# Three periods of distances, from the start of the edge stage to the end of the attention sums

## What was changed

The functions of the distances (`load_distances`, `distances`, `turn_distances`, `square_distances`, `guess_distance_roots`, `gelus`, `sum_distances`, `norm_distances`), their tiles and their semaphores move ahead of the stage "first", and take the engine as an argument. Each engine's list for "first" now ends with its part of periods 0, 1 and 2 (`FORE`), ahead of the barrier. The edge stage's loops start at turn 0; what stood in turns -3 to -1 beside the distances is written ahead of the loop. The work tiles in `XT` move to its end. `linear` and `rows_made`, which count PE's two milestones of a turn, are now `lins_made` and `turns_made`, since they count on from one stage to the next. `number_tail`, a small calculation of DVE on where the last unfinished node lies, gets one more condition: two instructions on 128 by 1.

```diff
+        def strip(n):
+            return XT[:, EP - (n + 1) * COLS:EP - n * COLS].rearrange("p (r f) -> p r f", f=F)
+        def D(n):
+            return XT[:, EP - (n % 4 + 1) * COLS:EP - (n % 4) * COLS]
...
+        FORE = [Period(Unit(0, k)) for k in range(-LEAD, 0)]
...
@@ stage "first", SP @@
                 slots(PAIRS, 5, slot)
+                for p in FORE:
+                    load_distances(sp, p)
                 for b in range(2):
                     sp.wait_ge(stored[b], 32 * ((PAIRS + 1 - b) // 2))
@@ PE @@
                 slots(PAIRS, 5, slot)
+                for p in FORE:
+                    distances(pe, p).then_inc(lins_made, 1)
+                    turn_distances(pe, p).then_inc(turns_made, 1)
@@ ACT @@
                 slots(PAIRS, 5, slot)
+                for p in FORE:
+                    square_distances(act, p)
+                    guess_distance_roots(act, p)
+                    gelus(act, p)
@@ DVE @@
                 slots(PAIRS, 5, slot)
+                for p in FORE:
+                    sum_distances(dve, p)
+                    norm_distances(dve, p)
...
@@ stage "second", SP @@
-                slots(STEPS, 3, slot, LEAD)
+                slots(STEPS, 3, slot)
@@ PE @@
-                    if u.off == -LEAD:
-                        count_tail()
...
-                    if u.off == -1:
-                        turn_lead()
...
-                slots(STEPS, 0, slot, LEAD)
+                count_tail()
+                turn_lead()
+                turn(Unit(0, 0))
+                slots(STEPS, 0, slot)
@@ ACT @@
-                slots(STEPS, 1, slot, LEAD)
+                copy(Unit(0, 0))
+                slots(STEPS, 1, slot)
@@ DVE @@
-                    if u.off == -LEAD:
-                        prepare()
-                    if u.off == 0:
-                        number_tail()
-                        start_targets()
...
-                slots(STEPS, 1, slot, LEAD)
+                prepare()
+                number_tail()
+                start_targets()
+                slots(STEPS, 1, slot)
```

More of the change, by code:

```diff
@@ new lines, in distances @@
+        def distances(pe, p):
+            atleast(pe, d_made, p.n)
+            if p.new():
+                pe.wait_ge(ea_in[p.n % 2], 16 * (2 * (p.n // 2) + 1 + len(sides(p.n))))
+                for j in range(4):
+                    c = slice(j * 128, (j + 1) * 128)
+                    last = nc.tensor.matmul(pX[0][:, c], ea[p.n % 2][:, c], Wd1[:, :], start=True, stop=True)
+            if p.old():
+                nc.tensor.matmul(pX[1][:, :], ones[:, :], b2parts[:, :, :].rearrange("k j m -> k (j m)"),
+                                 start=True, stop=False)
+                for j in range(4):
+                    c = slice(j * 128, (j + 1) * 128)
+                    last = nc.tensor.matmul(pX[1][:, c], d1[:, c], Wd2[:, :], start=False, stop=(j == 3))
+            return last
@@ new lines, in turn_distances, with square_distances @@
+        def turn_distances(pe, p):
+            pe.wait_ge(d_normed, p.n + 1)
+            for k in range(2):
+                for j in range(4):
+                    if (p.new(), p.old())[k]:
+                        last = nc.tensor.transpose(pX[k][:, j * 128:(j + 1) * 128],
+                                                   nrm[k][:, 2 * j:2 * j + 2, :].rearrange("p r f -> p (r f)"), ident)
+            return last
+        def square_distances(act, p):
+            act.wait_ge(lins_made, p.n + 1)
+            atleast(act, d_summed, p.n)
+            for k in range(2):
+                if (p.new(), p.old())[k]:
+                    last = nc.scalar.activation(d_sq[k][:, :, :], by_rows(pX[k]), ACT.Square, scale=F ** -0.5)
+            last.then_inc(d_squared, 1)
@@ new lines, in gelus @@
+        def gelus(act, p):
+            act.wait_ge(turns_made, p.n + 1)
+            if p.new():
+                last = nc.scalar.activation(d1[:, :], pX[0][:, :], ACT.Gelu, bias=c128("b1"), scale=c128("g1"))
+            if p.old():
+                last = nc.scalar.activation(D(p.n - 1), pX[1][:, :], ACT.Gelu, bias=c128("b2"), scale=c128("g2"))
+            last.then_inc(d_made, 1)
+            act.add_instruction(mybir.InstLoadActFuncSet(
+                name=nc.get_next_instruction_name(), engine=mybir.EngineType.Activation, act_func_set_id=EXP_AND_LN))
@@ L1519, in values @@
                     nc.tensor.matmul(pW[:, :], ident, D(u.off), start=False, stop=True)
[L1521 to L1543, removed]
                 def falls(u):
@@ L1588, in slot @@
                     if p.valid():
-                        last = turn_distances(p)
+                        last = turn_distances(pe, p)
                     if u.valid(STEPS):
```

182 lines of the change are left out of this document (83 added, 99 removed).

## What the kernel has to compute

```python
# first layer: attention over 4 heads, projection, ELU, residual, layer norm
x = _layernorm(x + _L0_gnn_ref(x, edge_index, edge_attr_16, ...), axis=-1)
# second layer
d = gelu(layer_norm(hood_coords @ Wd1 + bd1, g1, b1))     # (25000, 64), the "distances"
d = gelu(layer_norm(d @ Wd2 + bd2, g2, b2))
w1, w2, w3 = features @ W1, features @ W2, features @ W3
logits = w1[target] - w2[source] + d
e = exp(logits - segment_max(logits, target)[target])
a = e / segment_sum(e, target)[target]
out = segment_sum(a * (w3[source] + d), target)
x = _layernorm(x + out, axis=-1)
```

## Baseline

| what | before |
|---|---|
| median of 3 runs | 1679.94 us (1673.39, 1681.29, 1679.94) |
| the profiled execution | 1682.82 us, of which the trace's span is 1680.9 us |
| busy share of the span: PE, DVE, ACT, POOL | 71%, 76%, 51%, 62% |
| stage "first" | 718.4 to 1076.2 us |
| stage "second" | 1076.2 us to the end |
| turns -3, -2, -1 of it (periods 0 to 2 alone) | 1076.2 to 1114.2 us |
| turns 0 to 24 | from 1114.2 us, about 22 us each |

### Profiler output for the unedited kernel

How to read it: one execution, slowest core, us unless ns; L and a number is a source line. 1 busy time by engine, 2 the same in 40 slices (tenths; PEclk the granted TensorE clock), 3 DMA queues, 4 the chain that set the end, 5 groups by cost and what they waited for, 6 DMA issues and landing times. The chain is left out here.

```text
span 1680.9 us, 19947 instructions
## 1 busy us (share of the span) xinstructions
PE 1199.9 (71%) x5229; PEld 753.8 (45%) x5253; DVE 1273.6 (76%) x2492; ACT 852.7 (51%) x1806; POOL 1037.9 (62%) x1043
## 2 busy tenths in 40 slices
PE   5888888888888830089999985267777766667762
PEld 4666665665665610024444443144444444444431
DVE  2999999999999959859999996146666666666673
ACT  1878877877878820024444441144444444444441
POOL 2777777777777700004777677554777777777755
PEclk9999999999999965579999996568887778888786
DMA  2556556665556540011222121022222222223210
GB/s 83 164 182 194 182 179 197 192 191 186 182 181 202 155 145 0 3 27 34 59 53 59 52 57 46 14 57 53 64 65 55 59 62 67 67 67 93 54 39 22
DMA packets 162060, 161.41 MB, mean 96 GB/s; under 512 B 82994, under 2 KB 99681, under 8 KB 161948
## 3 DMA queue, kind: packets, MB, share of 16 engines
q1 hardware_dynamic: 130300, 130.40, 25.0%
q0 software_dynamic: 31648, 29.74, 8.2%
HBM read 66.78 MB, written 82.77 MB: 89 GB/s over the span
## 5 line engine op out<-in xcount | busy, mean ns | idle before, releaser
L465 POOL DMA_INDIRECT dense_pairs<-in_x_dram,gix x392 | 405.1, 1033 | 181.6 <-issue 125.8
L1437 POOL DMA_INDIRECT out_dram<-second_orow,last_rows x196 | 207.3, 1058 | 105.8 <-issue 56.1
L1431 POOL DMA_INDIRECT second_sources<-x_table,gix x196 | 205.6, 1049 | 70.8 <-issue 59.5
L1011 POOL DMA_INDIRECT x_table<-first_xr,first_stage x200 | 205.3, 1026 | 54.3 <-issue 51.7
L491 PE MATMUL twin<-AC,dense_hb 128*128 128x256 f32 x784 | 194.2, 391 | 60.0 <-DVE dense_hb L643 60.0
L491 PEld LDWEIGHTS twin<-AC,dense_hb 128*128 128x128 f32 x784 | 142.0, 191 | 89.7 <-DVE dense_hb L643 74.1
L1005 POOL COPY first_stage<-first_rows 128x4 int32<-128x4 int32 x50 | 10.1, 201 | 210.9 <-POOLq L718 131.4
L483 PE MATMUL bank<-dense_xT,Mblk 128*128 128x512 f32 x196 | 107.0, 628 | 11.4 <-ACT dense_xT L579 11.4
L499 PE MATMUL bank<-prm,dense_xT 128*128 128x128 f32 x784 | 106.3, 278 | 5.4 <-DVE dense_yc L687 2.2
L1058 PE MATMUL twin<-first_zb,Mhead 128*128 128x512 f32 x200 | 109.7, 634 | 0.1
L1527 PE MATMUL twin<-Wd,second_ea 7*128 7x128 f32 x200 | 49.4, 422 | 75.6 <-ACT XT L1667 74.8
(11 more groups left out here) (337 smaller groups left out, 3171.0 us busy)
## 6 DMA issues: line engine op xcount, KB each, us to landing
dense_rows<-in_x_dram SPq DMA_DIRECT2D x98, 256.0 KB, 3.5
x_table<-dense_xr SPq DMA_DIRECT2D x98, 256.0 KB
out_dram<-dense_orow SPq DMA_DIRECT2D x98, 256.0 KB
XT<-dense_turned SPq DMA_DIRECT2D x50, 256.0 KB, 2.6
target_rows<-first_xr SPq DMA_DIRECT2D x50, 128.0 KB, 2.5
dense_pairs<-in_x_dram,gix POOLq DMA_INDIRECT x392
second_targets<-target_rows SPq DMA_DIRECT2D x49, 128.0 KB, 2.5
first_mask<-mask_rows SPq DMA_DIRECT2D x50, 64.0 KB
```

The lines of the kernel that those rows point to most:

```text
L465: pool.indirect_dma_start(out=pairs[b][:, j % 4, F * (j // 4):F * (j // 4) + F], out_offset=None, in_=x, in_offset=bass.IndirectOffsetOnAx ...
L1011: pool.indirect_dma_start(out=x1, out_offset=bass.IndirectOffsetOnAxis(ap=stage[b][:, 4 * s + j:4 * s + j + 1], axis=0), in_=xr[b][:, 2 * ...
L1431: pool.indirect_dma_start(out=sources[u.off % 3][:, j, F * s:F * s + F], out_offset=None, in_=x1, in_offset=bass.IndirectOffsetOnAxis(ap=g ...
L1437: pool.indirect_dma_start(out=out, out_offset=bass.IndirectOffsetOnAxis(ap=last_rows[:, at:at + 1], axis=0), in_=orow[u.off % 4][:, 2 * j ...
```

## Measured

Run time went down by 0.92%.

| kernel | medians of runs on the same chip, us | ratio, 95% interval |
|---|---|---|
| changed, first comparison | 1664.57 against 1680.62 | 0.9908, 0.9883 to 0.9933 |
| changed, second comparison | 1666.74 against 1677.86 | 0.9926, 0.9906 to 0.9946 |
| changed, third comparison | 1668.17 against 1681.70 | 0.9925, 0.9907 to 0.9944 |

The change makes the kernel faster by 12.4 to 15.5 us of 1680 by the three ratios, 13.5 in the mean. The kernel before has 1680.62 us in the first comparison and 1679.94 in the table ahead of the prediction, since a fourth run joined the three. The first profiled execution took 1665.09 us, with a span of 1663.3 (before: 1682.82 and 1680.9).

A forecast was written before the change was run, and what follows sets the result against it. Three periods behind a barrier awaiting POOL set turn 0; PE, ACT and DVE pace the rest. 38.01 before against 11.91 + 15.44 = 27.35 us saves 10.7: 1669.3 us, range 1662 to 1678.

The forecast's parts named there:

- last `xr` to the issue of the row of ones: Ahead of the barrier: SP's loads follow its last stores, the row of ones issued at 1049.95 us.
- that load's landing: Ahead of period 0: the load lands 2.6 us after issue, so PE starts at 1052.55 (1052.2 to 1053.3).
- the chain of three periods: Ahead of the barrier: period 0's first weight load to the last table load's end keeps its 35.28 us.
- from its end to the edge stage: At the barrier: the edge stage begins 0.27 us after the last engine's end, at 1088.10 us.
- barrier to turn 0: Behind the barrier: only unit 0's gathers and PE's transposes hold period 3 and turn 0, for 15.44 us.
- The part behind turn 0: Edge stage from period 3 to the span's end: 566.7 us as before, within 5.
- the clock's earlier rise: Turn 0 on PE: dense work begins 2.1 us earlier in the turn, perhaps winning about 1 us; only in the range.
- POOL's last 7.6 us: Rival at the barrier: POOL's silence starts after the other engines arrive; gain only 3.0 us, 1676.9; chance 0.14.
- POOL is not the bound: Rival in the edge stage: POOL paces it, all turns end 11.9 us later, 1691.8 us; chance 0.08.
- The rhythm of the clock: Rival in the turns: PE's alternating granted clock shifts, 5 us either way: 1664 or 1674 us.
- its 22.32: POOL's idle time before its first scatter, waiting for DVE's first `orow`; predicted to shrink to some 11 us.
- a better rhythm of the clock: In the turns: half of the ten or so slow turns become fast; gain of 13 us and more, chance 0.10.

The follow-up runs named there:

- e5: The changed kernel run a second time with its own profile, nothing edited; profiled span 1665.8 us.
- e9: The kernel before run again for a second profile, nothing edited; profiled span 1674.0 us.
- e4: The kernel before with stage "first" closed without POOL's drain; ratio 0.9954 (0.9938 to 0.9970), 7.7 us less.
- e10: The changed kernel run a third time, nothing edited; 1668.17 us, profiled span 1665.7 us.
- e7: As e6, with the last stage too closed without POOL's drain; 1646.51 us, ratio 0.9810 against the kernel before.
- e6: The changed kernel with two periods ahead of the barrier, loads at the stage's beginning, no POOL drain there; 1651.63 us, ratio 0.9843 against the kernel before.
- e12: The changed kernel with 24 identity transposes in PE's wait for turn 0's gathers; 1665.51 us, ratio 0.9912 against the kernel before.
- e8: As e7, with 20 identity transposes in PE's idle time ahead of turn 0; 1642.37 us, ratio 0.9785 against the kernel before.

## Afterwards

### Why the prediction was right, step by step

The mechanism held: the periods run beside POOL's tail, the barrier comes later by what stands out of it, and the gathers take the periods' place behind it. The steps, all counted from the last `xr` in the first profile:

| step | predicted, us | measured, us |
|---|---|---|
| last `xr` to the issue of the row of ones | 2.34 | 2.46 |
| that load's landing | 2.61 | 1.55 |
| the chain of three periods | 35.28 | 35.21 |
| from its end to the edge stage | 0.27 | 0.25 |
| barrier to turn 0 | 15.44 | 15.18 |
| sum, last `xr` to turn 0 | 55.94 | 54.65 |
| saved there, of 66.60 | 10.7 | 11.95 |

The chain was moved at the length that it had before, which was the author's estimate, and it held: PE's granted clock is 0.50 from 1076 to 1103 us of the kernel before and 0.50 over the chain of the changed kernel, 1048.52 to 1083.73.

**The mis-sized term is the landing.** I took 2.61 us from a load of 64 by 512 elements that PE was seen to wait for the earlier trace rows, the only such row. The row of ones is 1 by 512 and the last of the three loads of its period. From its issue to PE's start it took 1048.52 - 1046.97 = 1.55 us, between 1.54 and 1.65 in the six profiles with this order. It lies below the bound of 2.2 that I took from the scatters, so the bound was wrong as well: a scatter on POOL's queue tells little about a load on SP's. The gathers' landing was close: PE's transposes began 1097.26 - 1094.81 = 2.45 us after the eighth gather, 2.5 predicted.

**The part behind turn 0 was rightly put at no change.** It was predicted within 5 us of 566.7. The means of three profiles are 565.6 before and 565.0 after. In the first pair alone they differ by 2.6 us (566.7 and 564.1), and taken as it stands this would have looked like the clock's earlier rise that the prediction kept out of its sum. e5 and e9 show that either kernel draws it either way.

**The rivals.** POOL's last 7.6 us do not come behind the other engines: 0.25 us from ACT's end to the edge stage, with POOL idle long before; in e4, where POOL's drain is left out, 7.3 us of them are gone. POOL is not the bound: no turn but the first waits for a gather, and 7.41 us of its 22.32 are left (8.68 and 11.17 in e10 and e5); some 11 were predicted, and the three values lie longest where turn 0 is longest. The rhythm of the clock did show, in turn 0, but hardly in the later turns, whose sum stays within 1.7 us over six profiles (some 0.9 of it in turn 1).

**The table load ahead of the barrier.** The last table load of the chain ends at 1083.73 and SP stands behind the barrier 0.25 us later, as at the first barrier (0.27 us), where no table load came last. So the load cost its own 1.28 us ahead of the barrier, with no further delay that these rows show.

**The time.** The forecast of 1669.3 us stood against a median of 1679.94, a saving of 10.7. The three comparisons give 15.5, 12.4 and 12.6 us, each uncertain by some 3 to 4. Of the mean of 13.5, 11.65 are the seam by the traces (1.0 more than predicted, nearly all of it the landing); the rest is no more than the scatter of the stages around it. The prediction left a gain of 13 us and more to a better rhythm of the clock; that the first comparison gave 15.5 all the same comes from the landing and from this scatter.

### What to carry to other kernels

At a barrier, write down every engine's chain on both sides of it, and move work until the two latest on either side are level: here a third of what was moved belonged back behind the barrier, beside the gathers, and that alone was worth 10 us. Before a difference of a few microseconds between two profiles is explained, split both at the same landmarks and take a second profile of each kernel: of 17.6 us here 11.95 belonged to the change. An engine that does nothing ahead of a barrier may still be what the barrier waits for (POOL's 7.3 us in e4); try its closing steps one by one.

### What the runs showed of the hardware

With `no_gpsimd_drain=True` at the close of the stage "first" (e4) the edge stage began 2.55 us after POOL's last scatter was issued instead of 9.82, 7.3 us sooner; at the end of the program (e7) the span ended 3.0 us after it instead of 7.8 (e6), 4.8 sooner. In all of these kernels POOL awaits its indirect DMAs by their semaphores; what it does in the time that the argument saves no run shows. In e12 PE's granted clock was 1.00 behind the filling and 0.50 at the start of turn 0, with 4.58 us of idle time just ahead of the transposes of unit 0, and turn 0 gained nothing. In e8 the last idle time ahead of those transposes was 1.78 us, the clock was still at 1.00, and turn 0 was 2.98 us shorter than in e7. And the stages ahead of the seam, 1045 us long, end anywhere within 4.9 us from one execution to the next (1043.36 to 1048.28).
